# A gated mixture-of-experts block on one core: the opening re-laid, picked context matrices, filler transposes and an earlier copy of y

## Chip, core and metric

The kernel runs on one core of a Trainium2 chip. The metric is the device time of one execution in microseconds; lower is better. Inputs are the float32 arrays of the reference.

## What is computed

x is 32 x 128 x 128 (batch, position, feature). Each position s picks one of 32 matrices (`ctx_1024[itok[s]]`, 128x128), and the normed x is multiplied by it, scaled and added. A second norm feeds a shared two-layer network and a mixture of 15 experts with the three largest softmax gates; the sum is scaled and added.

```python
def _L0_xattn_ref(x, layer_idx, weight):
    w = weight[layer_idx]
    return jnp.einsum('bsd,sod->bso', x, w)

def _L0_ffn_ref(x, router_W, router_b, sW1, sb1, sW2, sb2, eW1, eb1, eW2, eb2):
    shared = jax.nn.relu(xt @ sW1 + sb1) @ sW2 + sb2
    probs = jax.nn.softmax(xt @ router_W + router_b, axis=-1)
    top_p, top_i = jax.lax.top_k(probs, K)              # K = 3 of E = 15
    cw = jnp.zeros((n, E)).at[jnp.arange(n)[:, None], top_i].set(top_p)
    h = jax.nn.relu(jnp.einsum('nd,edh->neh', xt, eW1) + eb1)
    ye = jnp.einsum('neh,ehd->ned', h, eW2) + eb2
    return (shared + jnp.einsum('ned,ne->nd', ye, cw)).reshape(b, l, d)

x = x + jnp.tanh(g_xattn[0]) * _L0_xattn_ref(_layernorm(x), itok_S_0_31, ctx_1024)
x = x + jnp.tanh(g_ffn[0]) * _L0_ffn_ref(_layernorm(x), ...)
```

## The kernel before

**Tiling.** The 128 positions are cut into 8 chunks of 16. A chunk is 512 tokens (32 batches by 16 positions), laid out as four tiles of 128. The shared network and the 15 experts are treated as 16 experts u = 0 to 15, expert 0 being the shared one.

**One expert.** Every float32 product with expert weights is made of three fp32r matmuls of 128x512: both factors are split in a high part (a copy rounded to fp32r) and a low part (the rest). `first(c, u)` (L533 to L535) writes z into one of four PSUM banks; VectorE's `scale` (L1038) applies bias, relu and gate, z to `t_all`; ScalarE's `hi_t` (L766) makes `t_hi`; GpSimd's `low` (L383) makes `t_lo`; `second(c, u)` (L559 to L561) adds w2 times t into `y_bank`. `second` runs LAG = 5 experts behind `first`. In the last chunk three of the `t_lo` are made by VectorE instead (`dve_lo`, L1046).

**End of a chunk.** After expert 15's `second`, one matmul with `off_rows` (`finish_y`, L577) adds the second layer's biases, and its semaphore `y_done` releases ScalarE's copy `y_sb` (`copy_y`, L751). There is one `y_bank`, so the next chunk's first `second` waits for `y_copied`. y is then transposed (L587), scaled and added to x by VectorE (`add_y`, L1015), and stored by SP (L265), four DMAs a chunk.

**The side chain.** Beside a chunk's experts runs what the next chunks need: statistics and norm of x, transpose, cross product with the picked matrices (L460), add, second norm, its transpose and split, router (L499, L501), softmax and top three on VectorE (L959 to L1007), exps on ScalarE (L725), transpose of the gates (L513), the copies `gatesT` and `gatesT_parts` (L741, L737). Tables such as `A_USUAL` and `B_USUAL` say at which expert u each step is written into each engine's program; `plan(c)` picks the tables. The order on every engine is so fixed by hand, and engines meet only by semaphores.

**Gates.** Each gate row must stand on all 128 partitions (`gates_all`). SP writes `gatesT` to a scratch in HBM and reads it back spread over the partitions, in groups of experts (`GROUP`, L257). `gates_all` is a single buffer, so a group is read when the chunk before has used it. In chunk 0 the first two groups, six experts, are spread without a DMA: TensorE multiplies `gatesT_parts` by a selector column (`spread_directly`, L571), ScalarE copies the bank (`copy_spread`, L758). Until chunk 0's gates come, the space of `gates_all` holds the raw context matrices and the raw first-layer weights.

**Opening.** SP loads x of chunk 0 (four DMAs), the 32 context matrices (four DMAs of 512 KB), x of chunk 1, then the weights. TensorE transposes the matrices in eight banks of four (L416), ScalarE and VectorE copy them alternately into `ctxT` (L774, L881). For chunk 0 TensorE reads the picked matrix directly from `ctxT` by a register (`cross_first`, L443), against a copy of xn that is padded with zeros (`xnT_first`), 16 matmuls per half. From chunk 1 on, SP gathers 16 picked matrices a chunk by DMA into `ctx_of_pos` (L240). Then come adds, norms and splits in two halves, `first_of_all`, experts 1 to 4, the 16 products of `offsets` (L602, columns of w2 with biases, two matmuls of one column each), the gates' transpose, and the spreads.

## Time and profile before

| | |
|---|---|
| runs shown | 281.08, 281.28, 283.76 us, median 281.28 |
| profiled execution | 282.3 us |
| its span, first to last instruction | 280.3 us |
| TensorE matmuls busy | 241.8 us, 86% of the span |
| VectorE / ScalarE / GpSimd busy | 185.2 / 132.2 / 190.2 us |
| mean granted clock of TensorE | 0.949 |
| DMA | 46.19 MB, mean 165 GB/s |

The span is from the first to the last instruction of one execution; 2.0 us lie around it. The engines work side by side, so busy times don't add up to the span. Matmuls overlap one another, and their ends are modelled: the rate of TensorE is read from one start to the next. A granted clock of 1.00 is 2.4 GHz, 0.50 is 1.2 GHz.

### The profile page before, as it was taken

The numbers are of one execution on the slowest core, as the hardware profiler recorded it, in microseconds if no ns is written. First come the engines' busy times: TensorE is split into PE (matmuls) and PEld (weight loads), VectorE is DVE, ScalarE is ACT, GpSimd is POOL, SyncE is SP. The second block draws the span as 40 slices with busy tenths as digits, with TensorE's granted clock in tenths as the row PEclk, the third lists the DMA queues.
The fourth block names the chain that finished last, engine by engine and source line by source line (L and its number), as shares of the span: only waits on it lengthen the run. The fifth ranks groups of instructions, "written<-read, shape, count | busy, mean of one in ns | idle before, by whom it ended". The sixth has DMA issues, their size and how long they took to land.

```text
span 280.3 us, 4658 instructions
## 1 busy us (share of the span) xinstructions
PE 241.8 (86%) x1297; PEld 191.2 (68%) x1297; DVE 185.2 (66%) x526; ACT 132.2 (47%) x250; POOL 190.2 (68%) x183
## 2 busy tenths in 40 slices
PE   0873995978977998799979997999799989997993
PEld 0862882766856786678767885788578868885881
DVE  4466717885487877478768777777867586644561
ACT  2323216752475358335662467246734653534430
POOL 5124712975697578658986798679957986869830
PEclk9996667699999999799999999999999999999999
DMA  5994308643596039901793189217901490167011
GB/s 128 289 276 110 99 8 277 211 118 101 150 373 206 0 80 354 314 10 42 257 351 109 42 265 361 89 37 256 375 14 29 170 407 1 44 256 305 1 37 37
DMA packets 29386, 46.19 MB, mean 165 GB/s; under 512 B 4249, under 2 KB 22970, under 8 KB 26418
## 3 DMA queue, kind: packets, MB, share of 16 engines
q1 hardware_dynamic: 28592, 45.76, 50.6%
q10 hardware_dynamic: 770, 0.15, 0.3%
q8 instruction: 10, 0.16, 0.2%
q14 instruction: 14, 0.11, 0.1%
HBM read 36.21 MB, written 2.34 MB: 138 GB/s over the span
## 4 chain that ended last, share of the span: by engine, by line
PE 63%; POOL 10%; issue 8%; DVE 7%; DMA 5%; ACT 3%; SPq 1%; DVEq 0%; POOLq 0%; ACTq 0%
PE y_bank L559 9%; PE z L533 9%; PE y_bank L560 8%; PE y_bank L561 8%; PE z L535 8%; PE z L534 8%; POOL t_lo L383 7%; PE att_bank L460 2%; DMA gates_all<-gates_scratch 2%; PE z L416 2%; DMA gates_all<-in_ctx 2%; PE small_bank L602 2%; ACT y_sb L751 1%; DVE logits L968 1%; PE small_bank L499 1%
## 5 line engine op out<-in xcount | busy, mean ns | idle before, releaser
L383 POOL TENSOR_TENSOR t_lo<-t_all,t_hi 128x512 fp32r<-128x512 f32 x125 | 159.7, 1292 | 60.8 <-ACT t_hi L766 58.9
L1038 DVE SCALAR_TENSOR_TENSOR t_all<-z,neg_b1T,gates_all 128x512 f32<-128x512 f32 x120 | 88.6, 744 | 54.1 <-PE z L535 33.7
L766 ACT ACTIVATE t_hi<-t_all 128x512 fp32r<-128x512 f32 x128 | 79.3, 628 | 71.2 <-DVE t_all L1038 68.8
L559 PE MATMUL y_bank<-t_hi,w_hi 128*128 128x512 f32 x128 | 52.5, 410 | 9.6 <-ACT y_sb L751 9.6
L533 PE MATMUL z<-x_hi,w_hi 128*128 128x512 f32 x127 | 55.3, 435 | 0.0
L560 PE MATMUL y_bank<-t_hi,w_lo 128*128 128x512 f32 x128 | 51.4, 401 | 0.0
L535 PE MATMUL z<-x_hi,w_lo 128*128 128x512 f32 x127 | 51.4, 404 | 0.0
L534 PE MATMUL z<-x_lo,w_hi 128*128 128x512 f32 x127 | 51.2, 403 | 0.0
L561 PE MATMUL y_bank<-t_lo,w_hi 128*128 128x512 f32 x128 | 51.1, 399 | 0.0
L559 PEld LDWEIGHTS y_bank<-t_hi,w_hi 128*128 128x128 f32 x128 | 24.5, 192 | 17.8 <-ACT y_sb L751 12.6
L535 PEld LDWEIGHTS z<-x_hi,w_lo 128*128 128x128 f32 x127 | 24.7, 194 | 6.1
L533 PEld LDWEIGHTS z<-x_hi,w_hi 128*128 128x128 f32 x127 | 24.9, 196 | 5.6 <-issue 1.4
L561 PEld LDWEIGHTS y_bank<-t_lo,w_hi 128*128 128x128 f32 x128 | 24.5, 191 | 6.0
L560 PEld LDWEIGHTS y_bank<-t_hi,w_lo 128*128 128x128 f32 x128 | 24.6, 192 | 5.4
L534 PEld LDWEIGHTS z<-x_lo,w_hi 128*128 128x128 f32 x127 | 24.9, 196 | 4.1
L699 ACT ACTIVATE xn<-x_sb,shift,rstd 128x128 f32<-128x128 f32 x28 | 12.2, 484 | 9.2 <-DVE shift L940 9.2
L687 ACT ACTIVATE xn<-x_sb,shift,rstd 128x128 f32<-128x128 f32 x24 | 10.5, 483 | 9.3 <-DVE shift L864 9.3
L416 PE MATMUL z<-ident,gates_all 128*128 128x128 f32 x32 | 6.3, 365 | 7.9 <-DMA gates_all<-in_ctx 7.9
L864 DVE SCALAR_TENSOR_TENSOR shift<-mean_var,rstd 128x4 f32<-128x4 f32 x6 | 7.5, 1256 | 6.8 <-POOL rstd L347 6.8
L940 DVE SCALAR_TENSOR_TENSOR shift<-mean_var,rstd 128x4 f32<-128x4 f32 x7 | 8.2, 1167 | 5.5 <-POOL rstd L364 5.5
L416 PEld LDWEIGHTS z<-ident,gates_all 128*128 128x128 f32 x32 | 5.3, 194 | 8.4 <-issue 7.8
L345 POOL TENSOR_SCALAR var_eps<-mean_var 128x4 f32<-128x4 f32 x8 | 1.8, 230 | 11.3 <-DVE mean_var L859 11.3
...
## 6 DMA issues: line engine op xcount, KB each, us to landing
gates_all<-gates_scratch SPq DMA_DIRECT2D x15, 1024.0 KB, 6.8
gates_all<-gates_scratch SPq DMA_DIRECT2D x8, 1280.0 KB, 8.1
ctx_of_pos<-ctxT SPq DMA_DIRECT2D x112, 64.0 KB, 4.7
...
```

Source lines behind the costliest of these rows:

```text
L383: pool.tensor_tensor(t_lo[n][:, :], t[n], t_hi[n][:, :].bitcast(F32), ALU.subtract).then_inc(t_lo_made_pool, 1)
L416: mm = nc.tensor.transpose(z[m % Z_BANKS][:, i * P:(i + 1) * P], ctx_raw[:, n, j + i, :], ident[:, :])
L533: nc.tensor.matmul(zu, w1_hi[:, u, :], x2_hi[p][:, :], start=True, stop=False)
L534: nc.tensor.matmul(zu, w1_hi[:, u, :], x2_lo[p][:, :], start=False, stop=False)
L535: nc.tensor.matmul(zu, w1_lo[:, u, :], x2_hi[p][:, :], start=False, stop=True).then_inc(z_done, 1)
L559: nc.tensor.matmul(y_bank[:, :], w2_hi[:, u, :], t_hi[n][:, :], start=u == 0, stop=False)
L560: nc.tensor.matmul(y_bank[:, :], w2_lo[:, u, :], t_hi[n][:, :], start=False, stop=False)
L561: mm = nc.tensor.matmul(y_bank[:, :], w2_hi[:, u, :], t_lo[n][:, :], start=False, stop=last)
L687: last = nc.scalar.activation(xn[:, i, :], x_sb[:, c * TILES + i, :], ACT.Identity, bias=shift1[:, i:i + 1], scale=rstd1[:, i:i + 1])
L699: last = nc.scalar.activation(xn2[:, i, :], x_sb[:, c * TILES + i, :], ACT.Identity, bias=shift2[:, i:i + 1], scale=rstd2[:, i:i + 1])
L766: nc.scalar.activation(t_hi[n][:, :], t[n], ACT.Copy).then_inc(t_hi_made, 1)
L1038: nc.vector.scalar_tensor_tensor(t[n], z[u % Z_BANKS][:, :], neg_b1T[:, u:u + 1], gates_all[:, u - 1, :], ALU.max, ALU.mult).then_inc(t_re ...
```

## The change

It has these parts.

- **Loads.** x of chunks 0 and 1 is loaded from ScalarE's queue, and SP starts with the context matrices. Each load of x and each store of a chunk is one DMA instead of four.
- **Picks.** `cross_first` no longer reads `ctxT` by register. VectorE and ScalarE copy the 16 picked matrices of chunk 0 into `ctx_of_pos[0]`, eight each, the address from a register, and the cross products take the same form as in later chunks. Chunk 1's 16 are picked by ScalarE in two batches, where SP gathered them. SP's first gather is chunk 2's, ten matrices early and six later.
- **Chunk 1's statistics and norm** go ahead of the context copies on VectorE, with buffers of their own; its transpose goes to `y_bank` between the context transposes.
- **Fillers.** `keep_awake` issues transposes of `ident` that nothing reads: 30 at the start, 16 and 6 around the first norm's transposes.
- **First experts.** `first_two` interleaves experts 0 and 1 with the router. `offsets` is cut in two halves around the gates' transpose.
- **GpSimd** makes four pieces of the low part of w1 after the first norm, then waits for the gates before anything else. Some pieces of w1_lo and w2_lo change engines.
- **Spreads.** Chunk 0 spreads four experts' gates directly, not six; groups of experts are 2, 2, 4 and 7 instead of 2, 4, 4 and 5. The direct spreads stand among experts 5 and 6.
- **y.** `copy_y` is written one expert earlier in ScalarE's program; the offsets matmul starts a chunk's y (for c > 0) instead of ending it, and the last `second` of a chunk releases the copy.
- **t_lo** of experts 6 and 13 in every middle chunk, and 0, 1 and 5 in chunk 0, is made by VectorE.
- **Tables.** Steps of chunks 1 and 2 come a step earlier or so.

```diff
-    Y_COPY, Y_TRANSPOSE, Y_ADD = LAG - 1, 10, 11
+    Y_COPY, Y_TRANSPOSE, Y_ADD = LAG - 2, 10, 11
...
-    GROUP = [range(0, 2), range(2, 6), range(6, 10), range(10, E)]
+    GROUP = [range(0, 2), range(2, 4), range(4, 8), range(8, E)]
...
     def dve_lo(c):
-        return [11, 13, 15] if c == LAST else []
+        return [0, 1, 5] if c == 0 else [11, 13, 15] if c == LAST else [6, 13]
...
-            for q in range(Q):
-                rows = x.rearrange("b (c q i) d -> c q b (i d)", q=Q, i=TILES)[c, q, :, :]
-                eng.dma_start(tiles_of(c)[32 * q:32 * q + 32, :], rows).then_inc(x_loaded[c], 16)
+            rows = x.rearrange("b (c q i) d -> c q b (i d)", q=Q, i=TILES)[c]
+            eng.dma_start(tiles_of(c), rows).then_inc(x_loaded[c], 16)
...
-            gather(1)
-            load_x(sp, 3)
+            gather(2, range(0, 10))
             write_gates(0)
 
+            sp.wait_ge(ctx_transposed, CTX_BANKS)
+            spread_gates(0, range(DIRECT, DIRECT + 1))
             sp.wait_ge(w1_lo_dve, len(W1_LO_DVE))
             sp.wait_ge(w1_lo_pool, len(W1_LO_POOL))
-            sp.wait_ge(ctx_transposed, CTX_BANKS)
-            spread_gates(0, range(DIRECT, len(GROUP)))
-            gather(2)
+            spread_gates(0, range(DIRECT + 1, len(GROUP)))
+            gather(2, range(10, POS))
...
-            lo_w1(0)
-            lo_w1(1)
+
+            pool.wait_ge(first_normed, 2)
+            for n in range(0, 4):
+                lo_w1(n)
+            pool.wait_ge(gates_done, 1)
+            pool.wait_ge(w2_lo_dve, 1)
             for n in range(len(W2_LO_POOL)):
                 lo_w2(n)
-            low(0, 0)
-            for n in range(2, len(W1_LO_POOL)):
+            for n in range(4, len(W1_LO_POOL)):
                 lo_w1(n)
...
                 for i in (2 * half, 2 * half + 1):
+                    pe.wait_ge(picked_dve, i + 1)
+                    pe.wait_ge(picked_act, i + 1)
                     for q in range(Q):
-                        mm = nc.tensor.matmul(first_att[half][:, i * D:(i + 1) * D], xnT_first[:, i, q, :],
-                                              ctxT[:, bass.ds(at[TILES * q + i], 1), :].rearrange("p a o -> p (a o)"),
-                                              start=q == 0, stop=q == Q - 1)
+                        mm = nc.tensor.matmul(first_att[half][32 * q:32 * q + 32, i * D:(i + 1) * D],
+                                              xnT[:, i, 32 * q:32 * q + 32], ctx_of_pos[0][:, TILES * q + i, :],
+                                              start=True, stop=True)
...
+            def keep_awake(n, bank):
+
+                for _ in range(n):
+                    nc.tensor.transpose(bank[:, 0:P], ident[:, :], ident[:, :])
+
             pe.wait_ge(ident_made, 2)
+            keep_awake(30, y_bank)
...
+            cross_first(1)
+            keep_awake(16, z[3])
+            transpose_first(0)
             pe.wait_ge(biases_loaded, 64)
...
+            keep_awake(6, z[3])
             transpose_first(1)
-            first_of_all()
-            for u in range(1, 5):
-                first(0, u)
-            offsets()
+            first_two()
+            first(0, 2)
+            first(0, 3)
+            first(0, 4)
+            offsets(range(0, 8))
             transpose_gates(0)
+            offsets(range(8, NE))
+            spread_directly(0)
             second(0, 0)
-            spread_directly(0)
+            spread_directly(1)
             cross(1)
-            spread_directly(1)
...
+            def pick(c, n):
+                return nc.scalar.activation(ctx_of_pos[c][:, n, :],
+                                            ctxT[:, bass.ds(at[c * POS + n - 2 * TILES], 1), :].rearrange("p a o -> p (a o)"),
+                                            ACT.Copy)
```

**The order around the turn to chunk 3, TensorE.** `z` rows are `first`, `y_bank<-t` rows `second`, `off_rows` the offsets matmul, `flip_bank` the transposes of xn. Before:

```order
L559 MATMUL y_bank<-t_hi,w_hi 128x512 [waits t_lo_made_pool,t_hi_made]
L560 MATMUL y_bank<-t_hi,w_lo 128x512
L561 MATMUL y_bank<-t_lo,w_hi 128x512
L577 MATMUL y_bank<-gatesT_parts,off_rows 128x512 [waits gatesT_parts_copied]
L432 MATMUL flip_bank<-ident,xn 128x128 [waits ln1_done,x2_lo_made,x2_hi_made]
L432 MATMUL flip_bank<-ident,xn 128x128 x3
L533 MATMUL z<-x_hi,w_hi 128x512 [waits t_ready]
L534 MATMUL z<-x_lo,w_hi 128x512
L535 MATMUL z<-x_hi,w_lo 128x512
L559 MATMUL y_bank<-t_hi,w_hi 128x512 [waits t_lo_made_pool,t_hi_made,y_copied]
L560 MATMUL y_bank<-t_hi,w_lo 128x512
```

After:

```order
L570 MATMUL y_bank<-t_hi,w_hi 128x512 [waits t_lo_made_pool,t_hi_made]
L571 MATMUL y_bank<-t_hi,w_lo 128x512
L572 MATMUL y_bank<-t_lo,w_hi 128x512
L441 MATMUL flip_bank<-ident,xn 128x128 [waits ln1_done,x2_lo_made,x2_hi_made]
L441 MATMUL flip_bank<-ident,xn 128x128 x3
L543 MATMUL z<-x_hi,w_hi 128x512 [waits t_ready]
L544 MATMUL z<-x_lo,w_hi 128x512
L545 MATMUL z<-x_hi,w_lo 128x512
L593 MATMUL y_bank<-gatesT_parts,off_rows 128x512 [waits gatesT_parts_copied,y_copied]
L570 MATMUL y_bank<-t_hi,w_hi 128x512 [waits t_lo_made_pool,t_hi_made]
L571 MATMUL y_bank<-t_hi,w_lo 128x512
```

The offsets matmul has moved from the end of a chunk's y to the start of the next one's, and the wait for `y_copied` with it. The semaphore that the copy waits for is now the last `second`'s.

**The same place on ScalarE.** `y_sb` is the copy of y, `t_hi` the split of an expert's t, `exps_sb` and `xnT` steps of the side chain. Before:

```order
L721 ACTIVATE x_hi<-flip_bank 128x512 [waits z_done,xn2_transposed]
L687 ACTIVATE xn<-x_sb,shift,rstd 128x128 x2
L766 ACTIVATE t_hi<-t_all 128x512 [waits y_added,t_ready] x3
L725 ACTIVATE exps_sb<-logits 128x60 [waits logits_shifted]
L708 ACTIVATE xnT<-flip_bank 128x512 [waits att_done,xn_transposed]
L751 ACTIVATE y_sb<-y_bank 128x512 [waits y_transposed,y_done]
L766 ACTIVATE t_hi<-t_all 128x512 [waits y_added,t_ready] x4
```

After:

```order
L749 ACTIVATE x_hi<-flip_bank 128x512 [waits z_done,xn2_transposed]
L713 ACTIVATE xn<-x_sb,shift,rstd 128x128 x2
L804 ACTIVATE t_hi<-t_all 128x512 [waits y_added,t_ready] x2
L789 ACTIVATE y_sb<-y_bank 128x512 [waits y_transposed,y_added]
L804 ACTIVATE t_hi<-t_all 128x512 [waits y_added,t_ready]
L753 ACTIVATE exps_sb<-logits 128x60 [waits logits_shifted]
L736 ACTIVATE xnT<-flip_bank 128x512 [waits att_done,xn_transposed]
L804 ACTIVATE t_hi<-t_all 128x512 [waits y_added,t_ready] x4
```

The copy of y stood behind the three splits shown, exps and xnT; it stands now behind two of the splits and ahead of the third, of exps and of xnT.

**The opening on TensorE**, from chunk 0's second half of cross products (`small_bank`) to the first expert matmul (`z<-x_hi,w_hi`); `z<-ident` alone is a filler, `xn` rows are transposes of the second norm. Before:

```order
L443 ISA
L443 MATMUL small_bank<-ctxT,t_all 128x128
L432 MATMUL z<-ident,xn 128x128 [waits ctx_copied_dve,ctx_copied_act,xn_early]
L432 MATMUL z<-ident,xn 128x128 x3
L470 MATMUL flip_bank<-ident,xn 128x128 [waits xnT_copied,first_normed]
L470 MATMUL flip_bank<-ident,xn 128x128
L470 MATMUL y_bank<-ident,xn 128x128 [waits first_normed]
L470 MATMUL y_bank<-ident,xn 128x128
L541 MATMUL z<-x_hi,w_hi 128x512 [waits w1_hi_made,first_hi]
```

After:

```order
L452 MATMUL small_bank<-ctx_of_pos,xnT 32x128 [waits picked_act,picked_dve]
L452 MATMUL small_bank<-ctx_of_pos,xnT 32x128 x3
L632 MATMUL z<-ident 128x128 x16
L480 MATMUL flip_bank<-ident,xn 128x128 [waits xnT_copied,first_normed]
L480 MATMUL flip_bank<-ident,xn 128x128
L647 MATMUL z<-ident,b1rows 128x16 [waits biases_loaded]
L648 MATMUL z<-ident,b2rows 128x16
L632 MATMUL z<-ident 128x128 x6
L480 MATMUL y_bank<-ident,xn 128x128 [waits xnT_copied,first_normed]
L480 MATMUL y_bank<-ident,xn 128x128
L552 MATMUL z<-x_hi,w_hi 128x512 [waits w1_hi_made,first_hi]
```

The transpose of chunk 1's xn has left this place, and fillers stand before and between the transposes that wait for the norms.

## Rows read from the trace of the kernel before

**Rows 1.** The page, part 2: granted clock of TensorE in 40 slices of 7.0 us.
```profile
PEclk9996667699999999799999999999999999999999
```

**Rows 2.** Windows: one chunk in the middle; busy us and instructions of each engine.
```profile
142.76:171.43 28.67, 26.93 (x154) 21.26 (x153) 21.43 (x62) 15.45 (x30) 22.88 (x21) 1.00 0.61 196
```

**Rows 3.** Timeline at the turn from chunk 2 to 3: start, us, engine, line, operation.
```profile
142.76 0.40 PE L577 MATMUL y_bank<-gatesT_parts,off_rows 80*128 80x512 f32 x1
...
143.66 0.39 PE L534 MATMUL z<-x_lo,w_hi 128*128 128x512 f32 x1
...
143.89 0.40 PE L535 MATMUL z<-x_hi,w_lo 128*128 128x512 f32 x1
...
144.50 0.25 ACT L725 ACTIVATE exps_sb<-logits 128x60 f32<-128x60 f32 x1 [0.81 <-DVE logits L968]
...
145.14 0.59 ACT L751 ACTIVATE y_sb<-y_bank 128x512 f32<-128x512 f32 x1
...
145.78 0.50 PE L559 MATMUL y_bank<-t_hi,w_hi 128*128 128x512 f32 x1 [1.49 <-ACT y_sb L751]
```

**Rows 4.** The waits view: total us, times, longest.
```profile
PE y_bank L559 <- ACT y_sb L751: 9.6, 7, 1.5
...
PE flip_bank L432 <- ACT xn L687: 3.1, 2, 1.7
...
PE flip_bank L480 <- ACT xn L699: 1.7, 2, 1.1
...
PE att_bank L513 <- DVE x_sb L921: 0.9, 1, 0.9
```

**Rows 5.** Timeline of the opening, to expert 7 of chunk 0.
```profile
7.86 3.84 PE L416 MATMUL z<-ident,gates_all 128*128 128x128 f32 x16 [7.86 <-DMA gates_all<-in_ctx]
...
13.69 0.86 PEld L416 LDWEIGHTS z<-ident,gates_all 128*128 128x128 f32 x8 [0.21 <-DMA gates_all<-in_ctx]
...
15.77 2.05 PE L443 MATMUL att_bank<-ctxT,t_all 128*128 x16 [0.98 <-DVE ctxT L881]
...
18.19 1.11 DVE L872 TENSOR_SCALAR xn<-x_sb,mean_var,rstd 128x128 f32<-128x128 f32 x4 [1.48 <-POOL rstd L347]
...
26.72 0.80 PE L541 MATMUL z<-x_hi,w_hi 128*128 128x512 f32 x1 [0.47 <-ACT x_hi L714]
...
29.09 0.22 DVE L959 TENSOR_TENSOR logits<-small_bank,router_bias 128x60 f32<-128x60 f32 x1 [1.12 <-PE small_bank L501]
...
33.19 2.83 POOL L369 TENSOR_TENSOR w_lo<-gates_all,w_hi 128x256 fp32r<-128x256 f32 x4
...
34.05 1.34 DVE L1004 CAST gates_tok<-gates_tok 128x60 fp32r<-128x60 f32 x2
...
42.61 0.75 DVE L1038 SCALAR_TENSOR_TENSOR t_all<-z,neg_b1T,gates_all 128x512 f32<-128x512 f32 x1 [6.51 <-ACT gates_all L758]
...
55.43 0.75 DVE L1038 SCALAR_TENSOR_TENSOR t_all<-z,neg_b1T,gates_all 128x512 f32<-128x512 f32 x1 [0.73 <-PE z L535]
```

**Rows 6.** Windows of TensorE: us, busy (instructions), granted clock, DMA share, GB/s.
```profile
23.00:24.00 1.00, 0.00 (x0) 0.63 0.37 100
...
36.00:37.00 1.00, 1.00 (x11) 0.96 0.00 0
37.00:38.00 1.00, 1.00 (x6) 0.50 0.00 0
```

**Rows 7.** The page, part 5: ScalarE's norm; busy us, mean ns of one.
```profile
L699 ACT ACTIVATE xn<-x_sb,shift,rstd 128x128 f32<-128x128 f32 x28 | 12.2, 484 | 9.2 <-DVE shift L940 9.2
```

**Rows 8.** Timeline: the same two casts of the gates in chunk 2's time.
```profile
150.99 0.29 DVE L1004 CAST gates_tok<-gates_tok 128x60 fp32r<-128x60 f32 x2
```

**Rows 9.** The page, part 6: issues, KB each, median us to landing.
```profile
gates_all<-gates_scratch SPq DMA_DIRECT2D x15, 1024.0 KB, 6.8
gates_all<-gates_scratch SPq DMA_DIRECT2D x8, 1280.0 KB, 8.1
```

**Rows 10.** Timeline of the end: the last issues.
```profile
276.62 1.79 ACTq L844 DMA_DIRECT2D out_dram<-out_sb  x4
```

More of the change, by code:

```diff
@@ L666, in _ @@
                         transpose_y(c - 1)
-            for u in range(NE - LAG, NE - 1):
+            for u in range(NE - LAG, NE):
                 second(LAST, u)
-            finish_y(LAST)
-            second(LAST, NE - 1, last=True)
             transpose_y_last(0)
```

306 lines of the change are left out of this document (177 added, 129 removed).

## The prediction

> **What bounds the kernel now.** I read four views in this order: the page's busy shares and slices, the timeline of the first 60 us, the waits at the turn from one chunk to the next, and the windows of one chunk in the middle. The page's clock line has two sorts of slices: digits 6 and 7 in slices 4 to 8 (21 to 56 us), and 9 after that, but for one 7 in the 17th slice (112 to 119 us) [rows 1]. So there are two regimes. From about 60 us the kernel runs at TensorE's own pace. A chunk in the middle takes 28.67 us, in which VectorE is busy 21.43, GpSimd 22.88, ScalarE 15.45 and TensorE 26.93 [rows 2]. Expert matmuls start 0.23 us apart there (143.66 and 143.89 in [rows 3]), and 96 of them are 22.3 us of the chunk. What keeps a chunk from being pure matmul work is one stop: the last expert matmul of a chunk's y is followed by the offsets matmul at 142.76, the four transposes and expert 5's first matmuls run up to 143.89, and the next y matmul starts at 145.78, released by ScalarE's copy of y. Without a stop it would come 0.23 after 143.89, so 1.66 us are lost. The copy is not late because y is late (142.76 + 0.40 = 143.16 is its end); it stands in ScalarE's queue behind expert 4's split, exps, which waits for VectorE's logits until 144.50, and the copy of xnT, and begins at 145.14 [rows 3]. The waits view adds this up: 9.6 us idle in 7 times [rows 4]. An idle time is counted from a matmul's modelled end, 0.16 us after the next could have started (0.39 against 0.23), so the loss is 9.6 + 7 x 0.16 = 10.7 us.
>
> The other regime is the opening. The chain there is: context loads (first transposes at 7.86, the last eight at 13.69), the last copy of ctxT, which releases chunk 0's cross products at 15.77, then small steps of VectorE, GpSimd and TensorE in turn up to the first expert matmul at 26.72; the gates of chunk 0 on VectorE from 29.09; and the first gated expert, 42.61 [rows 5]. TensorE's granted clock is 0.63 in the stretch from 23 us, in which TensorE has no work at all; it is back by 36 and falls again to 0.50 at 37, in a stretch that the offsets' one-column matmuls fill: eleven a us before, six after [rows 6]. The slices have it back for good at 56. Granted 0.50 is the lower level, 1.2 GHz, at which everything on TensorE takes about twice as long.
>
> **The change, part by part.** All sums are against the profiled execution: span 280.3 us, 282.3 with what lies around it; the median of the runs shown is 281.28, so a saving in the span is taken off 281.28.
>
> A. Opening up to the first expert matmul. The context loads no longer stand behind x's four issues: up to 1.8 us earlier (the first was issued at 2.55, and 0.72 is free). The engines of the DMA are full there, so the gain lies between 0 and 1.8. After them VectorE has more ahead of its last ctxT copy (both chunks' statistics and norms; four norms are 1.11 [rows 5]), so I end the copies at 13.9, 1.6 earlier than 15.5. Then come 8 picks each on VectorE and ScalarE, new work that the trace does not have. Bounds: 0.128 each, the 16 register-picked matmuls of 2.05 us, which a register costs next to nothing [rows 5], and 0.48 each, ScalarE's 128x128 norm [rows 7]. I take 0.25, nearest to VectorE's 128x128 norm (1.11 / 4): 2.0 us, to 15.9, and keep 1.0 and 3.9. What goes in return: VectorE's statistics and norm of chunk 1, which ended at 18.19 + 1.11 = 19.3 and held up the first add; they are ahead of the copies now. From 15.9, 16.0 with the hand-over: two adds of 0.48, two statistics of 0.75, the second half's rstd 1.1, norm 0.6, transposes 0.5, split 0.4, make 16.0 + 2.4 + 1.1 + 0.7 + 0.5 + 0.6 = 21.3, against 26.72: 5.4 saved.
>
> B. Up to the first gated expert. The router's eight matmuls took from 27.2 (26.72 and one expert matmul) to 29.09, 1.9 us; at the full clock 0.95, and one expert matmul more ahead: to 22.7. The gates then took 29.09 to 36.1 = 7.0 us; two of their steps are long only because GpSimd runs at the same time (two casts take 1.34 at 34.05 beside GpSimd's splits of w1 at 33.19 [rows 5], and 0.29 in a later chunk [rows 8]; the step ahead of them is as long by half a us, that behind by as much). GpSimd now waits until the gates are done, and some 2.1 us go: gates at 27.6. TensorE is just ready then (15 expert matmuls of 0.23 and half of the offsets, 16 matmuls at eleven a us). Transposes and the copy of the parts end at 28.9, the second half of the offsets at 30.0, spread 0 at 30.5, its copy and gatesT at 31.7, spread 1 at 32.2, cross product of chunk 1 at 33.2, VectorE's add and half the statistics, which now stand ahead, 1.2: the first gated expert is scaled at 34.6 with a full clock, 35.7 with a low one; I take 35.2, that is 7.4 saved with A.
>
> C. Experts 1 to 7 of chunk 0, from 42.61 to 55.43 = 12.8 us [rows 5]. VectorE is the bound there and keeps it: six gated steps of 0.75, splits of w1, w2 and two t_lo (four or five of 0.68), statistics of two chunks, shift, offsets: 12.3 us and some waits. I take 13.3, 0.5 lost. Experts 4 to 7 now get gates by DMA: 1 MB at 6.8 us [rows 9] after a write of some 2, from 31.7, is in at 41, and expert 4 (step 5) is due at about 44. If that cover is gone, what is missing is lost once. The SP queue has its ten gathers over by then; what waits behind the two spreads there is chunk 2's last six gathers, due at step 11.
>
> D. The stops after that. Besides y, five stops of TensorE stand in the waits view, for xn and for the add of x: 3.1 in 2, 1.7 in 2 and 0.9 [rows 4], with 0.16 each 6.5 us. All are in chunks 0 and 1. Shift, norm, cross and add of chunk 2 come a step earlier, and GpSimd, whose rstd they wait for, loses two splits of 1.29 per chunk. I take 3.9, six tenths; the bounds are 0 and 6.5. The y copy of chunk 0 adds 1.1.
>
> E. The y copy of chunks 1 to 6. It goes ahead of expert 4's split and so of exps and xnT; the offsets go first in the next y. y ends at 142.93 then, the copy runs to 143.54, and TensorE has transposes and three matmuls until 144.1: nothing is left to wait for. For chunks without such transposes some 0.15 stays. Of 10.7 us less chunk 0's 1.2, 9.2 are saved. What this moves: expert 4's split comes up to 0.6 later; it is needed five experts on, 7 us. The two t_lo on VectorE bring it to 21.4 + 1.4 = 22.8 of a chunk of 27.0 us, GpSimd to 20.3. Groups of gates end at 15 with seven experts: 1.8 MB instead of 1.3, but due at step 9 instead of 11; by the trace's 8.1 us for 1280 KB [rows 9] it is in about 2 us before that.
>
> F. The clock's 7 in the 17th slice stands where the y stop of chunk 1 is. A mean of 0.7 to 0.8 over 7 us is 2.8 to 4.2 us at the lower level, and half of that is lost: I take 1.9, saved if the stop was the reason.
>
> G. The last stores: four issues in 1.79 on ScalarE's queue [rows 10] become one: 1.3 saved. Stores in between give SP 1.3 us per chunk, hidden.
>
> Sum: 7.4 - 0.5 + 3.9 + 1.1 + 9.2 + 1.9 + 1.3 = 24.3. 281.28 - 24.3 = 257.0.
>
> **A rule of the skill against it.** 52 of the new instructions are filler transposes, to hold the clock (30 ahead of the context, 22 around chunk 0's norms). The trace has no fillers, but from 7.86 to 15.51 TensorE had nothing but transposes, and they sped up: sixteen in 3.84 us at first, eight weight loads in 0.86 at 13.69 [rows 5]; I hold that against the rule. The Trainium skill, "TensorE: Matmul & The Clock Gate", Part 4 (PE-mode transpose), says that transposes are not seen as work by the clock's gate and that the full clock does not engage for them. By that rule B's figures would be those of the first rival.
>
> **The rivals.**
> 1. The fillers don't hold the clock. From 21 to 35 us TensorE then runs at the lower level: the router costs 0.9 more, and after it thirteen expert matmuls (0.20 more each, 2.6) and the offsets (0.05 more each, 1.6) end later than the gates, less 0.6 for what overlaps. 4.5 us: 261.5. For it: the clock fell at 37 under small matmuls that filled the time. Against: the transposes above sped up, and only one-column matmuls stood at 37.
> 2. Picks and loads are dear. Picks of 0.48 cost 1.9 in A, 1.4 more in ScalarE's six ahead of the first split, and ten more of them ahead of exps 2.0; with a context no earlier than before, 1.3. 6.6 us: 263.6.
> 3. VectorE takes over the pace in the middle. It has 4.2 us of slack in 27.0, much of it between steps that wait in turn for GpSimd and ScalarE. If a chunk stays at 28.7, E and F are gone: 268.1.
> 4. Slower than before: the same mechanism, dearer. VectorE's two t_lo stretch its steps that share the memory with GpSimd (0.29 to 1.34 above). To eat the 13.2 us of the rest as well, seven chunks must take 28.7 + 1.9 = 30.6 us each; above that the kernel is slower, at 31.0 it is 284. VectorE's busy time would have to rise from 22.8 to near 30.
> 5. Better: the stops of D are all gone and the low clock with them, 4 to 5 more: 252.5.
>
> **How the numbers follow.** Forecast 0.43, better 0.15, rival 1 0.20, rival 2 0.12, rival 3 0.08, rival 4 0.02. The likeliest is 257.0. The range takes in the better case's lower part and rivals 1 and 2 with some of their sum: 250.5 to 265.0. About 1% is what a measurement of this kernel can tell. Everything but rival 4 is far beyond it: faster 0.97, same 0.01, slower 0.02.
>
> **What would show it.** In the changed profile: the clock at 1.00 from 21 to 28 us; first expert matmul near 21.3; picks near 0.25 us; first gated expert near 35; no idle before the offsets matmul at u = 5, and ScalarE's y copy within 0.1 us of the last y matmul's end; chunks 27.0 us apart; no 7 in the clock line in the middle; one store on each queue at the end. Chunks at 28 or more, or a first gated expert after 40, would prove it wrong.

## Result and profile after

The changed kernel takes **295.36 us** (median of 4 runs, 294.76 to 299.98), the kernel before 281.18 in the same set: ratio 1.052, 95% interval 1.044 to 1.060. It is slower by 5%, where 257.0 was forecast. A few executions of a kernel are clearly slower than its others, and ratios leave them out, such as the one of 299.98 here and one of 342.77 in e12.

The page's clock line, to be held against [rows 1]:

```profile
PEclk9757885599999999999899988999599989999997
```

The 7 of slice 17 is gone, but the opening has slices of 5, and from slice 20 on the clock falls about once in each chunk: to 8 in slices 20, 24 and 25, and 33, and to 5 in slice 29. Windows of one chunk in the middle, as in [rows 2], and of half a microsecond in which a chunk's store is under way (us, busy time by engine, granted clock, share of busy DMA engines, GB/s):

```profile
168.34:199.06 30.72, 28.38 (x155) 22.47 (x155) 23.32 (x64) 15.68 (x30) 20.30 (x19) 0.94 0.55 173
197.00:197.50 0.50, 0.50 (x4) 0.41 (x3) 0.50 (x1) 0.50 (x2) 0.00 (x0) 1.00 0.25 94
```

The chunk is 30.7 us, not 28.7, and 0.94 is its clock: something makes TensorE wait. SyncE's queue around the same turn:

```profile
161.82 0.65 SPq L276 DMA_DIRECT2D out_dram<-out_sb  x1
...
162.52 0.45 SPq L259 DMA_DIRECT2D gates_scratch<-gatesT  x1
...
168.30 1.51 SPq L269 DMA_DIRECT2D gates_all<-gates_scratch  x3
```

The store is one issue, the write of the gates follows at 162.52, and the three spreads that wait for that write are issued at 168.30, 5.8 us later. Before the change this took 1.7 us. The DMA view from 125 to 140 us gives the write's own landing time, and the waits view of SyncE's queue the sum over the kernel:

```profile
gates_scratch<-gatesT SPq DMA_DIRECT2D x1, 30.0 KB, 5.8
```

```profile
SPq L269 <- DMA gates_scratch<-gatesT: 33.5, 7, 6.0
```

That was 9.0 in 7 times before. What it does to the chunk is in the timeline:

```profile
172.29 0.75 DVE L1093 SCALAR_TENSOR_TENSOR t_all<-z,neg_b1T,gates_all 128x512 f32<-128x512 f32 x1 [0.76 <-DMA gates_all<-gates_scratch]
...
173.74 0.25 PE L509 MATMUL small_bank<-router_parts,x_hi 128*128 128x32 f32 x1 [1.13 <-issue]
...
177.30 0.60 ACT L789 ACTIVATE y_sb<-y_bank 128x512 f32<-128x512 f32 x1 [1.59 <-PE y_bank L572]
...
178.82 0.39 PE L593 MATMUL y_bank<-gatesT_parts,off_rows 80*128 80x512 f32 x1
```

The gates of expert 1 land late, VectorE waits, x_lo stands behind that on VectorE, and TensorE stops 1.13 us before the router's matmuls, which need x_lo. There was 0.25 of idle at this place before. The clock falls behind the stop: expert matmuls start 0.43 apart from 175 to 177 us. The stop of [rows 3] before y's first matmul, however, is gone: y is copied at 177.30, and the offsets follow at 178.82 without idle. The waits view sums this up (compare [rows 4]):

```profile
DVE bn L906 <- DMA x_sb<-in_x: 13.2, 2, 10.3
...
DVE t_all L1093 <- DMA gates_all<-gates_scratch: 12.3, 5, 4.5
...
ACT scales L826 <- DMA scales_in<-in_g_ffn: 9.0, 1, 9.0
...
PE small_bank L509 <- issue: 6.6, 5, 2.2
...
PE att_bank L523 <- DVE x_sb L976: 5.1, 5, 1.2
...
PE y_bank L593 <- ACT y_sb L789: 1.5, 1, 1.5
```

Of the seven waits for the copy of y one is left, before the last chunk's y (at 268.4). New are x (13.2 us in the opening), the scales, the router, and 5 waits before the gates' transposes, for VectorE's add of x. The opening, against [rows 5]:

```profile
13.24 0.87 DVE L906 BATCH_NORM_STATS2 bn<-x_sb 128x6 f32<-128x128 f32 x4 [10.27 <-DMA x_sb<-in_x]
...
17.46 0.87 DVE L906 BATCH_NORM_STATS2 bn<-x_sb 128x6 f32<-128x128 f32 x4 [2.94 <-DMA x_sb<-in_x]
...
17.90 0.20 ACT L826 ACTIVATE scales<-scales_in 128x2 f32<-128x2 f32 x1 [8.96 <-DMA scales_in<-in_g_ffn]
...
19.24 1.11 DVE L925 TENSOR_SCALAR xn<-x_sb,mean_var,rstd 128x128 f32<-128x128 f32 x4
...
19.66 1.09 ACT L812 ACTIVATE ctxT<-z 128x512 f32<-128x512 f32 x2 [1.56 <-issue]
...
20.40 1.12 PE L441 MATMUL flip_bank<-ident,xn 128*128 128x128 f32 x4 [12.32 <-DVE xn L925]
...
26.27 1.71 ACT L833 ACTIVATE ctx_of_pos<-ctxT 128x128 f32 x8 [0.72 <-DVE ctxT L934]
...
34.00 0.73 PE L552 MATMUL z<-x_hi,w_hi 128*128 128x512 f32 x2 [0.47 <-ACT x_hi L742]
```

x of chunk 0 is there at 13.2 (5.25 before the change), that of chunk 1 at 17.5. The norm of chunk 0 stands behind the statistics of chunk 1 in VectorE's program, so it waits for the second of them too, and comes at 19.24. The scales, 0.5 KB each, come at 17.90, and ScalarE's first copy of a context bank stands behind them. TensorE, which had transposed 16 matrices by 8, waits 12.3 us for xn. The picks are cheap (8 in 1.71). The first expert matmul comes at 34.0, not 21.3.

### The profile page after: what moved, and what is told of

It reads as the page before. It is cut to its first block, busy times and chain, and to the rows that moved or that the text cites. A ratio compares the mean times of both kernels' runs of the same rounds, so it can differ in the third digit from the quotient of the medians.

```text
span 294.1 us, 4736 instructions
## 1 busy us (share of the span) xinstructions
PE 249.4 (85%) x1347; PEld 198.3 (67%) x1347; DVE 195.9 (67%) x548; ACT 136.5 (46%) x269; POOL 169.1 (57%) x165
## 4 chain that ended last, share of the span: by engine, by line
PE 55%; issue 12%; POOL 10%; DVE 10%; DMA 9%; ACT 2%; ACTq 0%; DVEq 0%; SPq 0%; POOLq 0%
POOL t_lo L391 9%; PE z L543 7%; PE y_bank L572 7%; PE y_bank L570 6%; PE y_bank L571 6%; PE z L545 6%; PE z L544 6%; DMA x_sb<-in_x 5%; DVE gates_tok L1059 2%; PE att_bank L471 2%; DMA gates_scratch<-gatesT 2%; PE flip_bank L441 1%; PE z L632 1%; DMA gates_all<-gates_scratch 1%; DVE t_lo L1102 1%
## 5 line engine op out<-in xcount | busy, mean ns | idle before, releaser
L391 POOL TENSOR_TENSOR t_lo<-t_all,t_hi 128x512 fp32r<-128x512 f32 x110 | 140.4, 1292 | 74.8 <-ACT t_hi L804 74.5
L572 PE MATMUL y_bank<-t_lo,w_hi 128*128 128x512 f32 x128 | 51.9, 405 | 0.0
L571 PEld LDWEIGHTS y_bank<-t_hi,w_lo 128*128 128x128 f32 x128 | 25.2, 197 | 6.3
L570 PEld LDWEIGHTS y_bank<-t_hi,w_hi 128*128 128x128 f32 x128 | 25.2, 197 | 6.1
L441 PE MATMUL flip_bank<-ident,xn 128*128 128x128 f32 x28 | 6.2, 363 | 15.4 <-DVE xn L925 12.3
L725 ACT ACTIVATE xn<-x_sb,shift,rstd 128x128 f32<-128x128 f32 x28 | 12.2, 486 | 11.2 <-DVE shift L995 11.2
L441 PEld LDWEIGHTS flip_bank<-ident,xn 128*128 128x128 f32 x28 | 4.6, 188 | 17.4 <-DVE xn L925 12.6
L906 DVE BATCH_NORM_STATS2 bn<-x_sb 128x6 f32<-128x128 f32 x32 | 6.9, 276 | 13.2 <-DMA x_sb<-in_x 13.2
L1102 DVE TENSOR_TENSOR t_lo<-t_all,t_hi 128x512 fp32r<-128x512 f32 x18 | 12.8, 710 | 0.8 <-ACT t_hi L804 0.7
L509 PE MATMUL small_bank<-router_parts,x_hi 128*128 128x32 f32 x32 | 7.6, 264 | 6.6 <-issue 6.6
```

Source lines behind the costliest of these rows:

```text
L391: pool.tensor_tensor(t_lo[n][:, :], t[n], t_hi[n][:, :].bitcast(F32), ALU.subtract).then_inc(t_lo_made_pool, 1)
L441: mm = nc.tensor.transpose(bank[:, i * P:(i + 1) * P], source[:, i, :], ident[:, :])
L570: nc.tensor.matmul(y_bank[:, :], w2_hi[:, u, :], t_hi[n][:, :], start=c == 0 and u == 0, stop=False)
L571: nc.tensor.matmul(y_bank[:, :], w2_lo[:, u, :], t_hi[n][:, :], start=False, stop=False)
L572: mm = nc.tensor.matmul(y_bank[:, :], w2_hi[:, u, :], t_lo[n][:, :], start=False, stop=ends)
L725: last = nc.scalar.activation(xn2[:, i, :], x_sb[:, c * TILES + i, :], ACT.Identity, bias=shift2[:, i:i + 1], scale=rstd2[:, i:i + 1])
```

## The experiments

Every kernel ran beside the kernel before on its chip. "Chunk 3" is from one scaling of expert 0 to the next on VectorE in the profile (28.65 before the change); "1st" is the first expert matmul (26.72 before), "c1" where chunk 1 begins (73.98 before).

| | edit | us | ratio to before (95%) | 1st | c1 | chunk 3 |
|---|---|---|---|---|---|---|
| | the changed kernel | 295.4 | 1.052 (1.044 to 1.060) | 34.0 | 78.0 | 30.8 |
| e1 | stores as four DMAs | 279.0 | 0.994 (0.990 to 0.998) | 32.4 | 76.2 | 28.3 |
| e2 | loads of x as four | 285.1 | 1.014 (1.000 to 1.027) | 27.0 | 70.8 | 30.8 |
| e3 | both | 273.7 | 0.975 (0.964 to 0.985) | 27.5 | 71.9 | 28.3 |
| e4 | before, stores as one DMA | 302.7 | 1.075 (1.063 to 1.088) | 26.6 | 73.8 | 30.9 |
| e5 | e3, y copied late | 285.9 | 1.014 (1.007 to 1.021) | 26.5 | 70.5 | 30.2 |
| e6 | e3, no t_lo on VectorE | 267.4 | 0.947 (0.940 to 0.954) | 27.1 | 71.0 | 26.9 |
| e7 | e3, no fillers | 277.7 | 0.985 (0.979 to 0.992) | 28.0 | 75.8 | 28.3 |
| e8 | e3, x on SyncE's queue | 277.4 | 0.983 (0.977 to 0.990) | 31.0 | 74.9 | 28.3 |
| e9 | changed, store to rows in a line (the output's order is left out) | 277.0 | 0.989 (0.985 to 0.992) | 32.5 | 76.9 | 28.3 |
| e10 | before, loads of x as one | 282.3 | 1.008 (1.004 to 1.012) | 27.9 | 74.1 | 28.7 |
| e11 | e6, add of chunk 1 later | 265.4 | 0.949 (0.945 to 0.954) | 27.8 | 69.5 | 26.9 |
| e12 | e11, x ahead of the context | 263.6 | 0.938 (0.934 to 0.943) | 25.9 | 69.0 | 26.9 |
| e13 | e3, only expert 13's t_lo | 268.0 | 0.951 (0.944 to 0.958) | 27.5 | 71.5 | 26.9 |
| e14 | e3, only expert 6's t_lo | 273.7 | 0.970 (0.963 to 0.977) | 27.8 | 72.1 | 28.3 |
| e15 | e6, y copied late | 280.7 | 0.993 (0.988 to 0.999) | 26.5 | 70.5 | 30.4 |
| e16 | e12, scales ahead of x | 260.3 | 0.930 (0.922 to 0.939) | 22.8 | 64.5 | 26.9 |
| e17 | e16, offsets behind a spread | 262.4 | 0.936 (0.928 to 0.943) | 22.4 | 67.3 | 26.9 |

### The DMA's form: e1 to e4, e9, e10

Loads and stores of the changed kernel were set back one by one (`Q = 4`; the waits count accordingly), and put alone into the kernel before:

```diff
-                rows = out.rearrange("b (c q i) d -> c q b (i d)", q=Q, i=TILES)[c]
-                sp.dma_start(rows, out_sb[c % 2][:, :, :].rearrange("p i d -> p (i d)")).then_inc(out_stored[c % 2], 16)
+                for q in range(Q):
+                    rows = out[:, c * POS + TILES * q:c * POS + TILES * q + TILES, :]
+                    sp.dma_start(rows.rearrange("b i d -> b (i d)"), out_sb[c % 2][32 * q:32 * q + 32, :, :]...)
```

> The changed kernel with its stores of a chunk as four DMAs of 32 partitions again, as before; x still comes as one DMA. Theory S (the store as one DMA is slow to land and holds up the write of the gates behind it: 5.8 us from issue to landing in the changed kernel, 1.6 before, so the gates of experts 1 and 2 land late and VectorE waits 0.76, 0.84, 1.82, 4.49 and 4.42 us for them): the gates' write lands in under 2.5 us, VectorE's waits for gates by DMA fall from 12.3 us to under 6, the chunks from 3 on fall from 30.8, 30.7 and 32.6 us to about 28.5, and the time to 286 (283 to 289). Rival V (VectorE's two t_lo per chunk make the chunks longer): chunks stay above 30 us, time 293 or more. Rival Y (the earlier copy of y does): the same as V.

> The changed kernel with each chunk of x loaded by four DMAs of 32 partitions (on the same two queues, at the same places); the stores stay one DMA. Theory L (one DMA for x is slow whatever the queue): x of chunk 0 lands by 6 us instead of 13.2, the first expert matmul comes from 34.0 down to about 26, time 287 (284 to 290). Rival Q (ScalarE's queue stands behind the 2 MB of context on SyncE's, whatever the form): x lands at 10 or later, the first expert matmul stays at 31 or later, time 292 to 296.

> Both of the above: x loads and stores as four DMAs each, all else as changed. If both theories hold and the two add: 278 (273 to 283), which is not slower than before; if V or Y are what costs: above 286.

> The kernel before with the stores alone as one DMA (in between and at the end). Theory S: the gates' write lands 5 to 6 us after its issue instead of 1.6, gates by DMA become late, chunks from 3 on lengthen by 1 to 2 us and the time is 288 (284 to 292). If V or Y are the cause: 281, as before, or 280 by the issues saved at the end.

e1: the write lands in 1.6 us again, the chunks are at 28.3, and it gained 16.4 us, 7 more than expected. e2 bore out both sides in part: x landed at 9.2, between the 6 of the one and the 10 of the other, so the form costs 4 us of the 8 by which x is late. e3 came out 4 us better than expected. The two do not simply add: the loads gain 10.8 us by the ratios in e2, where the stores are still slow, and 5.4 from e1 to e3. e4, the kernel before with nothing but the stores changed, lost 7.5%, some 21 us where 7 were expected (at most 11): VectorE's waits for gates by DMA went from 9.6 to 25.0 us, and the mean granted clock from 0.949 to 0.911. How the 21 us divide between the two is not shown.

One DMA or its shape? e9 keeps one DMA of 256 KB and changes only DRAM's side:

```diff
-                rows = out.rearrange("b (c q i) d -> c q b (i d)", q=Q, i=TILES)[c]
+                flat = out.rearrange("b s d -> (b s d)")[c * P * TILES * D:(c + 1) * P * TILES * D]
+                rows = flat.rearrange("(p n) -> p n", p=P)
```

> The changed kernel with its stores still one DMA each, of the same 256 KB from the same tile, but to 128 rows of 2 KB that lie one behind the other in the output, so that DRAM's side of the DMA is a list of 128 rows and not a list of 4 lists of 32. (The rows so land in the wrong order: this kernel leaves out the rearrangement of the output by batch and position.) Theory S1 (it is the outer dimension of 4 that makes the DMA slow: the share of busy DMA engines stands at 0.25 while such a store runs, four of sixteen): the write of gates behind it lands in under 2.5 us, the time is that of e1, 279 (277 to 281). Rival S2 (any single DMA of 256 KB is slow, four smaller ones are what is fast): the write lands after 5 us or more and the time stays at 293 or more.

Its DMA view and a window of half a microsecond while the store runs:

```profile
out_dram<-out_sb SPq DMA_DIRECT2D x1, 256.0 KB, 2.0
gates_scratch<-gatesT SPq DMA_DIRECT2D x1, 30.0 KB, 1.8
```

```profile
131.00:131.50 0.50, 0.50 (x3) 0.39 (x3) 0.00 (x0) 0.28 (x1) 0.50 (x1) 1.00 1.02 373
```

The same bytes from the same tile land in 2.0 us, with all DMA engines busy (1.02) at 373 GB/s; the changed kernel's store stood at 0.25 and 94 GB/s. The single DMA is not what is slow. Nor is it the stride between rows in DRAM, which the four DMAs of e1 have too. What is left is the outer dimension of 4 (`q`), which e9 has replaced by one of 128. The Trainium skill, "DMA: Bandwidth & Descriptors", Rules for kernel authors (Use all 16 engines), says it: an outermost dimension of size c below 16 confines a DMA to at most c engines. The trace agrees: 0.25 is four of sixteen.

> The kernel before with x alone loaded by one DMA per chunk, on SyncE's queue as before, chunk 0 first. Theory L1 (form): with the queue to itself x of chunk 0 lands 3 to 4 us later than the 5.25 of before, at 8 to 9, and holds nothing but xn(0); the context behind it comes a little earlier on 12 engines and later on four; time 281 to 285. Rival (only the queue and the context ahead matter, not the form): x lands at 5.3 and the time is 281.

e10: x at 8.04 instead of 5.25, as theory L1 has it, the context's first transposes 1.4 later (9.26), the first expert matmul 1.1 later, the time 0.8% up. In the kernel before, the form of the loads alone costs little, since the context's transposes did not wait for xn.

### VectorE's share of t_lo: e6, e13, e14

With the DMAs mended a chunk still took 28.3 us, and TensorE stopped 1.22 us before the gates' transposes. `dve_lo` for chunks 1 to 6 became `[]` (e6), `[13]` (e13) and `[6]` (e14) instead of `[6, 13]`.

> e3 with no t_lo on VectorE in chunks 1 to 6 (all on GpSimd, as before). Theory W (the new stop of 1.2 us before the gates' transposes comes because VectorE, with two t_lo of 0.67 us more, reaches the add of x late): the stop shrinks below 0.4 us, chunks 3 to 5 are 27.5 us, the time 270 (267 to 272). Rival G (GpSimd sets when t_lo is there, and freeing it is what lets the earlier copy of y pay): chunks go back to 28.7 or more and the time to 277 or more.

> e3 with only expert 13's t_lo on VectorE in chunks 1 to 6 (expert 6's back on GpSimd). Theory W6 (expert 6's t_lo, which stands on VectorE between its gated step and the gates' last steps and add of x, is what makes TensorE wait 1.2 us before the gates' transposes; in e3 it costs 0.68 itself, and moves the two casts of the gates, which take 1.42 there and 0.29 in e6, onto a t_lo of GpSimd's): the casts are back at 0.29, the stop goes, chunks 3 to 5 are 26.9 us and the time is that of e6, 267.4 (266.5 to 269). Rival W13 (expert 13's, which delays the statistics for the next norm, costs as much): chunks above 27.5, time above 270.

> e3 with only expert 6's t_lo on VectorE in chunks 1 to 6. Theory W6: as e3, chunks 28.2 us, the casts 1.4, the stop 1.2, time 273.5 (272 to 275). Rival W13: chunks at 27.5 or below, time 270 or less.

e6 gained more than expected, with chunks at 26.9; e13 and e14 fell on the side of expert 6, by the us. In e14 the two casts of the gates take 1.42 us at this place and TensorE waits 4.9 us in 4 times for the add, as in e3; in e13 they take 0.29, and 0.3 us in one wait is left. The place in e3:

```profile
172.10 0.75 DVE L1099 SCALAR_TENSOR_TENSOR t_all<-z,neg_b1T,gates_all 128x512 f32<-128x512 f32 x1 [0.67 <-PE z L550]
...
172.76 0.68 DVE L1108 TENSOR_TENSOR t_lo<-t_all,t_hi 128x512 fp32r<-128x512 f32 x1
...
173.36 0.21 DVE L1061 TENSOR_TENSOR gates_tok<-probs,struck 128x60 f32<-128x60 f32 x1
...
173.59 1.29 POOL L396 TENSOR_TENSOR t_lo<-t_all,t_hi 128x512 fp32r<-128x512 f32 x1 [2.68 <-ACT t_hi L809]
173.61 1.42 DVE L1065 CAST gates_tok<-gates_tok 128x60 fp32r<-128x60 f32 x2
...
175.87 0.74 DVE L982 SCALAR_TENSOR_TENSOR x_sb<-att_bank,scales,x_sb 128x512 f32<-128x512 f32 x1
...
176.76 0.62 PE L528 MATMUL att_bank<-ident,gates_tok 128*112 128x128 f32 x4 [1.22 <-DVE x_sb L982]
```

and in e6:

```profile
168.94 0.75 DVE L1099 SCALAR_TENSOR_TENSOR t_all<-z,neg_b1T,gates_all 128x512 f32<-128x512 f32 x1 [0.67 <-PE z L550]
...
169.61 0.21 DVE L1061 TENSOR_TENSOR gates_tok<-probs,struck 128x60 f32<-128x60 f32 x1
...
169.86 0.29 DVE L1065 CAST gates_tok<-gates_tok 128x60 fp32r<-128x60 f32 x2
...
171.00 0.74 DVE L982 SCALAR_TENSOR_TENSOR x_sb<-att_bank,scales,x_sb 128x512 f32<-128x512 f32 x1
...
172.22 0.60 PE L528 MATMUL att_bank<-ident,gates_tok 128*112 128x128 f32 x4
```

From the scaling of expert 7 to the add of x it is 3.77 us in e3 and 2.06 in e6. Of the difference 0.6 is t_lo itself. The other 1.13 is the two casts of the gates: t_lo moves them onto GpSimd's own t_lo, which starts 0.02 us ahead of them, and they take 1.42 instead of 0.29. The Trainium skill, "SBUF — State Buffer", Who interferes with whom, says that a cast may enter a mode that shares a port pair with GpSimd, and that whoever issues first keeps it for its whole instruction. The trace agrees: the casts end 0.15 after GpSimd's t_lo.

### The copy of y: e5, e15

```diff
-    Y_COPY, Y_TRANSPOSE, Y_ADD = LAG - 2, 10, 11
+    Y_COPY, Y_TRANSPOSE, Y_ADD = LAG - 1, 10, 11
```

> e3 (loads and stores as four DMAs) with the copy of y back behind the steps of expert 4 (Y_COPY = LAG - 1), all else the same. Theory E' (the earlier copy does remove the stop before the next y, and what it gains is partly eaten by a new stop before the gates' transposes, 1.2 us per chunk): the stop of about 1.5 us comes back, chunks 3 to 5 go from 28.3 to about 29.3 us, and the time from 273.7 to 279 (277 to 282). Rival (the earlier copy gains nothing, since TensorE was made to wait elsewhere in any case): 274, within 1.

> e6 (no t_lo on VectorE) with the copy of y late again (Y_COPY = LAG - 1). Theory E (the early copy is worth about 1.7 us in each of seven chunks): chunks 3 to 5 go from 26.9 to 28.6 us, the stop of 1.5 before y's first matmul is back, and the time is 279 (277 to 281). Rival (the early copy alone gains less than 1 us a chunk, the rest came from the gates' groups or the order of the offsets): 274 or less.

Both brought the stop back, as expected, but 12 and 13 us came of it instead of 5 and 12. In e15 TensorE waits 9.0 us in 7 times before the offsets, 1.73 at most (9.6 in 7 times and 1.49 before the change); in chunk 3 (30.4 us) the clock fell with it to 0.94, in chunk 4 (28.9) it did not. The clock lines of e6 and e15:

```profile
PEclk9869965599999999999999999999999999999998
PEclk9979955899999999799989999999979999999998
```

The 7 of slice 17 is back with the late copy, and two more dips with it.

### The fillers: e7

`keep_awake` returned at once, so 52 transposes of the identity were left out.

> e3 without the 52 filler transposes of the identity on TensorE (they write banks that are written again before use, so the output is the same). Theory F (the fillers hold TensorE's clock in the opening): the granted clock in 20 to 28 us falls from 1.00 to 0.6 or less, the first expert matmul comes 0.5 to 1 us later and the time is 276 (274.5 to 279). Rival (they hold nothing that matters: transposes aren't counted, or other work holds it): the clock at 20 to 28 us is the same and the time 273 to 274.

Windows of 2 us, e3 and then e7:

```profile
22.00:24.00 2.00, 2.00 (x29) 1.59 (x25) 1.65 (x6) 1.83 (x7) 0.59 (x2) 1.00 0.04 8
24.00:26.00 2.00, 1.25 (x11) 0.81 (x10) 1.29 (x7) 0.78 (x4) 1.28 (x3) 1.00 0.13 38
26.00:28.00 2.00, 1.53 (x11) 1.10 (x11) 1.39 (x7) 1.65 (x7) 1.38 (x3) 1.00 0.35 103
```

```profile
22.00:24.00 2.00, 1.13 (x20) 0.42 (x16) 1.50 (x6) 1.62 (x6) 0.37 (x2) 0.63 0.00 0
24.00:26.00 2.00, 0.45 (x2) 0.29 (x2) 1.43 (x7) 1.02 (x6) 1.38 (x3) 0.50 0.10 30
26.00:28.00 2.00, 1.28 (x7) 0.60 (x5) 1.02 (x4) 1.37 (x4) 1.28 (x3) 0.50 0.36 104
```

TensorE's clock is 1.00 with the fillers, and 0.63 and then 0.50 without. The time, 4.0 us more by the medians and 2.9 by the ratios, is at the theory's side, and the first gated expert comes at 46.6 instead of 41.6. The Trainium skill, "TensorE: Matmul & The Clock Gate", Part 4 (PE-mode transpose), says that the full clock does not engage for transposes; the measurement differs and decides: the two kernels differ by transposes of the identity alone, and only the one that has them is at 2.4 GHz.

### The opening: e8, e11, e12, e16, e17

> e3 with x of chunks 0 and 1 issued on SyncE's queue as before the change (chunk 0 ahead of the context, chunk 1 behind it). Theory Q (in e3 x still lands at 9.1 us because it shares the DMA engines with 2 MB of context issued ahead of it): VectorE's first statistics start at 5.3, TensorE's stop of 5 us in the midst of the context transposes goes, the first expert matmul moves from 27.5 to about 24.5, and the time from 273.7 to 271 (269 to 273). Rival (what is saved is lost again at the gates, where VectorE waits 5.7 us for chunk 1's cross product, or because the context lands later by as much): 273 to 275.

e8 was neither: 3.6 us slower than e3. x of chunk 0 came at 5.3, but x of chunk 1, behind the context, at 14.3, and its statistics stand ahead of all context copies on VectorE.

> e6 (loads and stores as four DMAs, no t_lo on VectorE in chunks 1 to 6) with the add of chunk 1's x one step later, behind the first gated expert's scaling, as before the change (add=1, stats2=1, rsqrt2=2, shift2=3, norm2=3). Theory A1 (the gates of expert 1 are in gates_all at 36.95 in e3, but VectorE stands before the add until 40.4, for chunk 1's cross product, so the change's earlier add costs 4.5 us at the first gated expert): the first gated expert is scaled at 37 to 38 instead of 41.6 and the time falls by 2 to 4, from 267.4 to 264.5 (262.5 to 266). Rival (VectorE then waits for the split of w1, or TensorE for spreads of gates, by as much): 267, within 1.

The wait in e3:

```profile
40.40 0.75 DVE L982 SCALAR_TENSOR_TENSOR x_sb<-att_bank,scales,x_sb 128x512 f32<-128x512 f32 x1 [5.69 <-PE att_bank L476]
```

e11: the first gated expert came at 37.4 instead of 41.9, but the second at 42.2, behind the split of w1; chunk 1 begins 1.5 earlier. The ratios, 0.949 and 0.947, don't tell e11 from e6.

e12 then put x of chunk 0 ahead of the context, x of chunk 1 on ScalarE's queue, chunk 1's statistics behind the second of VectorE's four context copies and its norm behind the last (its transposes behind the last bank on TensorE).

> e11 with x of chunk 0 on SyncE's queue ahead of the context, x of chunk 1 on ScalarE's, and chunk 1's statistics and norm behind the copies of the context's banks on VectorE, its transposes last on TensorE. Theory X (what made x first slower in e8 was x of chunk 1, which landed at 14.3 and stands ahead of the context's copies on VectorE): TensorE's stop of 6 us in the midst of the context transposes shrinks to 2 or less, the first expert matmul comes at 22 to 24 instead of 27.1, and the time is 4 to 5 below e11's, 260 (257 to 263). Rival (the copies of the context were bound by its loads or by ScalarE): first expert matmul at 26 or later, time within 1 of e11's.

A gain of 3 us by the ratios, less than expected; the first expert matmul was at 25.9. Its timeline says what was next:

```profile
11.21 0.20 ACT L831 ACTIVATE scales<-scales_in 128x2 f32<-128x2 f32 x1 [4.22 <-DMA scales_in<-in_g_ffn]
...
12.96 1.08 ACT L817 ACTIVATE ctxT<-z 128x512 f32<-128x512 f32 x2 [1.55 <-issue]
...
13.71 3.55 PE L433 MATMUL z<-ident,gates_all 128*128 128x128 f32 x16 [2.68 <-ACT ctxT L817]
```

```diff
             act.dma_start(idx_raw[:, :], ...)
-            load_x(act, 1)
             act.dma_start(scales_in[:, 0:1], g_xattn.partition_broadcast(P)).then_inc(scales_loaded, 16)
             act.dma_start(scales_in[:, 1:2], g_ffn.partition_broadcast(P)).then_inc(scales_loaded, 16)
+            load_x(act, 1)
```

> e12 with the two loads of scales (0.5 KB each) issued ahead of chunk 1's x on ScalarE's queue. Theory T (in e12 ScalarE's first copy of a context bank stands behind the tanh of the scales, which waits until 11.2 for a load issued behind x; TensorE then waits 2.7 us for that copy): the tanh comes at about 5, ScalarE's first context copy at 8.5 to 9 instead of 12.96, TensorE's stop of 2.7 goes, the first expert matmul moves from 25.9 to 23 to 24, and the time from 263.6 to 261 (259.5 to 262.5). Rival (the context's loads or VectorE's copies are what bounds): first expert matmul at 25.3 or later, time within 1 of e12's.

```profile
6.82 0.20 ACT L831 ACTIVATE scales<-scales_in 128x2 f32<-128x2 f32 x1
...
7.99 0.60 ACT L817 ACTIVATE ctxT<-z 128x512 f32<-128x512 f32 x1 [0.97 <-PE z L433]
...
22.81 0.73 PE L558 MATMUL z<-x_hi,w_hi 128*128 128x512 f32 x2 [0.47 <-ACT x_hi L747]
...
32.32 0.75 DVE L1099 SCALAR_TENSOR_TENSOR t_all<-z,neg_b1T,gates_all 128x512 f32<-128x512 f32 x1 [2.30 <-ACT gates_all L801]
```

The tanh comes at 6.8 and the first copy at 8.0, and TensorE's stop is gone: e16 bears theory T out, and is the fastest kernel of the study: 260.3 us, 7% below the kernel before.

> e16 with the second half of the offsets' one-column matmuls (1.84 us) behind the first spread of gates and the first y matmuls on TensorE, not ahead of them. Theory O (in e12 the gates' parts are copied at 33.3 and the spread starts at 34.25, held by these matmuls; behind it TensorE waits for the copy of gatesT anyway): the first gated expert comes 0.9 earlier than in e16, time 0.5 to 1 lower, 260.3 (259 to 262). Rival: the offsets, now later, hold the second spread and chunk 1's cross product, and nothing is gained: as e16, within 0.7.

e17: the first gated expert 0.9 earlier, as expected, but the second 2.1 later (39.2 against 37.1) and chunk 1 2.9 later. The rival named the mechanism, that the second spread and chunk 1's cross product stand behind the offsets now, but it expected no loss: the time is 2.1 us above e16's.

## Why the prediction was wrong

**The change part, step by step.** The forecast was 24.3 us less; 14.2 more were measured, 38.4 apart. The ladder from the changed kernel to e16, by the ratios (times 281.2 us), adds up to it, within 0.4: stores 16.3, loads of x 5.4, the t_lo on VectorE 7.9, the add -0.7 (not resolved), x and the order of its norms 3.1, the scales 2.2, and e16 is 4.6 above the forecast by its ratio. The shares hold for this order of the steps only, as e2 shows, and the last 4.6 us are not traced to a term.

- **G, and the stores in between ("hidden").** This is the step that failed most. It counted issues and not what they move: one DMA of four lists of rows runs on a quarter of the engines. The 1.1 us saved on SyncE's queue (1.76 against 0.65 for the issues) were paid with 4.2 us on the write of the gates, which stands right behind the store and on which the next chunk's experts wait. At the end of the kernel the last instruction of VectorE ends at 289.3 and the span at 294.1: 4.8 us, where it was 3.7 before [rows 10]. G was to save 1.3 and lost 1.1; with four DMAs again (e1) the end takes 3.5.
- **A, the loads.** "Up to 1.8 earlier" was the context's side alone, and it came: the first transposes start at 6.17 instead of 7.86. x was given no cost: it went from the head of one queue onto another, beside 2 MB of context, in the slow form, and the scales' loads behind it. It is needed first, since TensorE transposes xn in the midst of the context's banks. On VectorE chunk 1's statistics, put ahead of chunk 0's norm, made chunk 0 wait for x of chunk 1 as well; the prediction priced that move by VectorE's work and not by this wait, and had the context copied at 13.9, where the last copy ends at 26.1. It did not ask who waits for what stands behind the moved issues on ScalarE's queue. The picks, by contrast, were sized well: 8 in 1.71 on ScalarE and in 1.18 on VectorE, 0.21 and 0.15 each against 0.25.
- **B.** First gated expert at 35.2 could not come with A late. With A's DMAs mended (e3) the way from the first expert matmul to it is 14.1 us against 13.9 forecast, and by the path that B names: VectorE's add of chunk 1, which the change puts ahead of expert 1's scaling, waits for TensorE's cross product. The add starts 12.9 us behind the first expert matmul in e3; B had the cross product 11.9 behind it. So the way was sized well. What B took as given is the order: with the add behind the scaling (e11, e16) the way is 9.5 us.
- **C.** From the first gated expert to the seventh's scaling there are 12.5 us, in the changed kernel and in e3, against 12.8 before and 13.3 forecast: the 0.5 us that C gave away do not show, and 0.3 were gained.
- **D.** It promised 3.9 us and gave nothing. None of the five stops went. The waits for xn are 3.1 in 2 and 2.6 in 2 in the changed kernel (3.1 and 1.7 before), and that for the add grew from one of 0.9 to 5.1 in 5 times, by the t_lo of expert 6. In e6, without it, 0.3 is left of the add, but the waits for xn are still 3.1 and 3.0.
- **E.** Right in its mechanism: of seven y waits one is left in the changed kernel, and none in e3. From e6 to e15 the late copy costs 13.1 us by the ratios, where E, chunk 0's 1.1 and F made 12.2 of it. With t_lo off VectorE a chunk takes 26.9 us, and the forecast was 27.0. What hid it is the t_lo on VectorE, which the forecast gave no cost: "VectorE to 22.8 of a chunk of 27.0" counted a share, and the step's place in VectorE's order was what counted. That casts stretch beside GpSimd stood in the prediction itself (1.34 against 0.29, [rows 5, 8]), as a gain in B and as rival 4's price, but not in the sum of E.
- **F.** The stop was the reason: slice 17 stands at 9 in every kernel with the early copy, and at 7 or 8 in e5, e10 and e15, which have the late one (in e4, whose slices are longer, the 8 is in slice 16). What it saves by itself no run shows.
- **The rivals.** Rival 1 (fillers hold nothing, 0.20) fell with e7. Rival 2 missed with the picks and had the loads too small. Rivals 3 and 4, VectorE as the bound of a chunk, named the right engine for a smaller part of the loss: VectorE is busy 23.3 of 30.7 us in the changed kernel and 23.6 of 28.3 in e3, so it does not set the pace. Rival 4's stretched casts are there, at 1.1 us a chunk, but rival 4 wanted VectorE busy near 30. Slower than before had 0.02. The rival that came true, a slow DMA ahead of a short one on which a chunk depends, was not among them.
